# A six-stage transformer forward on Trainium2: the mixer's match on GpSimd, and every passage between stages rewritten

**Trace summary.** How to read it: one execution, slowest core, us unless ns; L and a number is a source line. 1 busy time by engine, 2 the same in 40 slices (tenths; PEclk the granted TensorE clock), 3 DMA queues, 4 the chain that set the end, 5 groups by cost and what they waited for, 6 DMA issues and landing times. The chain is left out here.

```text
span 498.5 us, 8707 instructions; the slowest of 8 cores (490.4 to 498.5 us)
## 1 busy us (share of the span) xinstructions
PE 448.4 (90%) x3187; PEld 346.2 (69%) x3187; DVE 281.8 (57%) x680; ACT 255.7 (51%) x527; POOL 159.1 (32%) x135
## 2 busy tenths in 40 slices
PE   5806999999999999999898899999889888999993
PEld 4804678667777777777665567769867776788882
DVE  4187473375555555555488788949428435444442
ACT  4462353544344344344486868775154447566661
POOL 3000475000653545599127000030009110344520
PEclk9855997899999999999999999979999889999998
DMA  7902980005599996600300000000196000456400
GB/s 192 239 24 83 235 206 1 1 1 137 150 326 274 324 288 180 175 1 1 129 0 1 0 2 0 2 0 1 31 251 148 1 9 1 112 149 181 116 1 23
DMA packets 27142, 49.81 MB, mean 100 GB/s; under 512 B 4091, under 2 KB 20068, under 8 KB 26236
## 3 DMA queue, kind: packets, MB, share of 16 engines
q1 hardware_dynamic: 27100, 49.26, 36.2%
HBM read 48.92 MB, written 0.29 MB: 99 GB/s over the span
## 5 line engine op out<-in xcount | busy, mean ns | idle before, releaser
L1112 DVE TENSOR_TENSOR ex_lo<-PS,ex_hi 128x372 bf16<-128x372 f32 x108 | 58.9, 545 | 70.7 <-ACT ex_hi L1075 70.2
L761 POOL TENSOR_TENSOR ex_ul<-ex_f 128x1536 bf16<-128x1536 f32 (+1 forms) x18 | 39.2, 2179 | 151.6 <-DMA ex_fd<-ex_down_dram 151.6
L1031 PE MATMUL PS<-ex_fd,ex_hi 128*124 128x192 bf16 x324 | 80.6, 249 | 2.5 <-DVE ex_lo L1112 2.5
L1033 PE MATMUL PS<-ex_fd,ex_lo 128*124 128x192 bf16 x324 | 80.0, 247 | 0.0
L1032 PE MATMUL PS<-ex_dl,ex_hi 128*124 128x192 bf16 x324 | 78.9, 244 | 0.0
L1075 ACT ACTIVATE ex_hi<-PS 128x372 bf16<-128x372 f32 x108 | 51.9, 481 | 38.6 <-DVE PS L1098 37.1
L1010 PE MATMUL PS<-ex_xh,ex_f 128*128 128x372 bf16 x168 | 53.6, 319 | 1.7 <-DVE ex_lo L1112 1.2
L1014 PE MATMUL PS<-ex_xr,ex_rl 128*128 128x372 bf16 x168 | 53.9, 321 | 0.0
L1013 PE MATMUL PS<-ex_xr,ex_f 128*128 128x372 bf16 x168 | 53.9, 321 | 0.0
L1012 PE MATMUL PS<-ex_xh,ex_ul 128*128 128x372 bf16 x168 | 53.8, 320 | 0.0
L1011 PE MATMUL PS<-ex_xl,ex_f 128*128 128x372 bf16 x168 | 53.7, 320 | 0.0
(11 more groups left out here) (300 smaller groups left out, 857.1 us busy)
## 6 DMA issues: line engine op xcount, KB each, us to landing
ex_f<-ex_up_dram SPq DMA_DIRECT2D x28, 384.0 KB, 8.7
ex_fd<-ex_down_dram SPq DMA_DIRECT2D x18, 576.0 KB, 10.1
ex_f<-ex_up_dram SPq DMA_DIRECT2D x10, 768.0 KB, 7.0
ex_f<-ex_up_dram SPq DMA_DIRECT2D x16, 192.0 KB, 5.2
mm_wr<-mm_wr_dram SPq DMA_DIRECT2D x1, 2304.0 KB, 15.4
mm_wi<-mm_wi_dram SPq DMA_DIRECT2D x2, 1024.0 KB, 12.5
at_w<-at_w_dram SPq DMA_DIRECT2D x4, 480.0 KB, 7.1
tok<-txt_dram SPq DMA_DIRECT2D x2, 924.0 KB, 12.8
```

The costliest lines, as they stand in the source:

```text
L761: po.tensor_tensor(self.ul[:, h, :], self.f0[:, h, :], self.high(self.f0, h, every), ALU.subtract)
L1031: pe.matmul(y, hi[:, c % NB, t], dh, start=(c == 0 and j != 1), stop=False)
L1033: ins = pe.matmul(y, lo[:, c % NB, t], dh, start=False, stop=(c == IC - 1 and j != 0))
L1112: v.tensor_tensor(lo[:, c % NB, :], up_bank(n), hi[:, c % NB, :], ALU.subtract).then_inc(lo_ready, 1)
```

**Starting point.**

- time, median of 3: 503.51 us
- profiled execution, its own time: 500.26 us
- its span on the slowest core: 498.5 us
- spans of the 8 cores: 490.4 to 498.5 us
- busy: PE / DVE / ACT / POOL: 448.4 / 281.8 / 255.7 / 159.1 us
- mean granted TensorE clock, slowest core: 0.938

**Reference program.**

```python
def _layernorm(x, axis=-1, eps=1e-05):
    m = jnp.mean(x, axis=axis, keepdims=True)
    v = jnp.var(x, axis=axis, keepdims=True)
    return (x - m) / jnp.sqrt(v + eps)
...
# the mixer (_L1_attn_ref)
    z = jax.nn.silu(_causal_dw_conv(x @ W_in, conv_w))
    ...
    p_w = jax.nn.softplus(score_scale[None, None, :] * s_raw + score_bias[None, None, :])
    p_w = jnp.clip(p_w * jnp.exp(log_tw), 0.0001, 5000.0)
    phi = k_scaled / (1.0 + jnp.abs(k_scaled)) * theta
    kvw = k5 * p_w[..., None, None]
    re = kvw * jnp.cos(phi)
    im = kvw * jnp.sin(phi)
    stack = jnp.concatenate([p_w, re.reshape(B, L, flat), im.reshape(B, L, flat)], axis=-1)
    cs = jnp.cumsum(stack, axis=1)
    ...
    match_re = (s_re * q_re + s_im * q_im) * scale
    match_im = (s_im * q_re - s_re * q_im) * scale
    ...
    out_n = _gated_rmsnorm(out_flat, x @ W_gate, gated_norm_weight)
    y_raw = jnp.einsum('blkf,kfn->blkn', out_n.reshape(B, L, K, 2 * H), W_readout)
    y_val, y_gate = jnp.split(y_raw, 2, axis=-1)
    y = (y_val * jax.nn.sigmoid(y_gate)).reshape(B, L, K * DIM_EXPAND)
    return y @ W_out
...
    h = _L0_tok_ref(x, L0_tok_W, L0_tok_b)
    h = jnp.concatenate([h, txt], axis=1)
    h = h + _L0_attn_ref(_layernorm(h, axis=-1), ...)
    h = h + _L0_ffn_ref(_layernorm(h, axis=-1), ...)     # 8 routed experts, top 2, and 2 shared ones
    h = h + _L1_attn_ref(_layernorm(h, axis=-1), ...)    # the mixer
    h = h + _L1_ffn_ref(_layernorm(h, axis=-1), ...)     # a block of its own: attention, then 8 experts, top 2
    return h
```

**Change tried.**

- Layer norm statistics: a `Spread` object, shared by all stages, is filled by VectorE at the end of a stage, tile by tile, right after the residual is added. The next `Norm` starts from it with the root (`known`); only the inner norm of the second attention still takes its own, now tile by tile.
- `Norm` copies `x0` out on ScalarE (`rows_a`) and `x1` on VectorE (`rows_b`). Activation tables are loaded ahead of their use. The dummy products of the passages are fewer: 28 to 12 or 10, 52 to 30, 24 to 8 and 8 to 5.
- The last products of an experts stage and of the mixer are ordered by row tile, and each tile has its own semaphore count. The output leaves in three DMAs within the last stage; the store phase is gone.
- The second attention's weights get the memory of the mixer's input weights and are loaded during the mixer.
- Mixer: `match` of chunks 0 to 4 goes to GpSimd, and `gated(c - 1)` stands on VectorE behind `rotate(c)` and `running(c)`. GpSimd adds up the squares of chunks 0 to 4, and TensorE reduces only that sum and the last chunk's squares (9 products, where there were 36). The third readout product of a chunk puts values and gates on the rows where they are used, so ScalarE evacuates it with one instruction for four. Bank choices and the order of `gate` and `conv(12)` change too. The first gated experts stage uses a free bank for its third product.

```diff
--- before.py
+++ after.py
@@ -306,13 +306,28 @@
                 act.activation(k.x1[0:D1, :], k.PS[0:D1, 7, 0:GT], ACT.Copy)
 
 
-class Norm:
-
-
-    def __init__(self, k, ctx, tag, src, xt, keep=None, gain=None):
-        self.k, self.src, self.xt, self.keep, self.gain = k, src, xt, keep, gain
+class Spread:
+
+
+    def __init__(self, k, ctx, tag):
         self.st = k.sb(ctx, tag + "st", [TP, NTILE * 6])
         self.mv = k.sb(ctx, tag + "mv", [TP, NTILE * 2])
+
+    def sums(self, v, src, t):
+        return v.bn_stats(self.st[:, t * 6:(t + 1) * 6], src[:, t * D:(t + 1) * D])
+
+    def aggregate(self, v, t):
+        return v.bn_aggr(self.mv[:, t * 2:t * 2 + 2], self.st[:, t * 6:t * 6 + 6])
+
+
+class Norm:
+
+
+    def __init__(self, k, ctx, tag, src, xt, keep=None, gain=None, spread=None):
+        self.k, self.src, self.xt, self.keep, self.gain = k, src, xt, keep, gain
+        self.known = spread is not None
+        self.spread = spread if self.known else Spread(k, ctx, tag)
+        self.st, self.mv = self.spread.st, self.spread.mv
...
 
     def vector(self, v, wait=None):
-        st, mv, src = self.st, self.mv, self.src
-        if wait is not None:
-            v.wait_ge(wait, NTILE)
-        for t in range(NTILE):
-            v.bn_stats(st[:, t * 6:(t + 1) * 6], src[:, t * D:(t + 1) * D]).then_inc(self.stats, 1)
-        v.wait_ge(self.stats, NTILE)
-        for t in range(NTILE):
-            v.bn_aggr(mv[:, t * 2:t * 2 + 2], st[:, t * 6:t * 6 + 6]).then_inc(self.aggr, 1)
+        mv, src = self.mv, self.src
+        if not self.known:
+            for t in range(NTILE):
+                if wait is not None:
+                    v.wait_ge(wait, t + 1)
+                self.spread.sums(v, src, t).then_inc(self.stats, 1)
+            for t in range(NTILE):
+                v.wait_ge(self.stats, t + 1)
+                self.spread.aggregate(v, t).then_inc(self.aggr, 1)
         v.wait_ge(self.sd_ready, 1)
@@ -355,41 +372,49 @@
             pe.transpose(k.PS[:, 0, j * TP:(j + 1) * TP], self.xt[:, j, 0:128], k.ident[0:TP, 0:TP])
             ins = pe.transpose(k.PS[0:D1, 1, j * TP:(j + 1) * TP], self.xt[:, j, 128:D], k.ident[0:TP, 0:TP])
         ins.then_inc(self.turned, 1)
-        k.keep_busy(pe, 8)
+        k.keep_busy(pe, 5)
         self.done(pe)
...
     def root(self, act):
-        act.wait_ge(self.aggr, NTILE)
+        if not self.known:
+            act.wait_ge(self.aggr, NTILE)
         act.activation(self.sd[:, :], self.mv[:, :].rearrange("p (t s) -> p t s", s=2)[:, :, 1], ACT.Sqrt,
                        bias=self.k.eps5[0:TP, :]).then_inc(self.sd_ready, 1)
 
-    def scalar(self, act):
+    def rows_a(self, act):
         k, gb = self.k, self.gb
-        self.root(act)
         if self.gain:
             act.wait_ge(self.gb_in, 64)
         act.wait_ge(self.turned, 1)
-        for c, (dst, n) in enumerate(((k.x0, 128), (k.x1, D1))):
-            if self.gain:
-                ins = act.activation(dst[0:n, :], k.PS[0:n, c, 0:GT], ACT.Identity,
-                                     scale=gb[0:n, 2 * c:2 * c + 1], bias=gb[0:n, 2 * c + 1:2 * c + 2])
-            else:
-                ins = act.activation(dst[0:n, :], k.PS[0:n, c, 0:GT], ACT.Copy)
-            ins.then_inc(self.x_ready, 1)
+        if self.gain:
+            act.activation(k.x0[:, :], k.PS[:, 0, 0:GT], ACT.Identity, scale=gb[:, 0:1], bias=gb[:, 1:2]).then_inc(self.x0_ready, 1)
+        else:
+            act.activation(k.x0[:, :], k.PS[:, 0, 0:GT], ACT.Copy).then_inc(self.x0_ready, 1)
+
+    def rows_b(self, v):
+        k, gb = self.k, self.gb
+        if self.gain:
+            v.wait_ge(self.gb_in, 64)
+        v.wait_ge(self.turned, 1)
+        if self.gain:
+            v.tensor_scalar(k.x1[0:D1, :], k.PS[0:D1, 1, 0:GT], gb[0:D1, 2:3], gb[0:D1, 3:4], ALU.mult, ALU.add).then_inc(self.x1_ready, 1)
+        else:
+            v.tensor_copy(k.x1[0:D1, :], k.PS[0:D1, 1, 0:GT]).then_inc(self.x1_ready, 1)
 
@@ -480,6 +505,8 @@
                 if inner:
                     outer.vector(v)
                     inner.vector(v, wait=outer.xt_ready)
+                    inner.rows_b(v)
+                    inner.done(v)
                 if smooth:
                     v.wait_ge(s["smooth_ln"], 4)
                     for c, n in enumerate((128, D1)):
@@ -548,14 +575,18 @@
                 for j in range(TPG):
                     v.wait_ge(s["y_mm"], j + 1)
                     r = resid[:, j * D:(j + 1) * D]
-                    v.tensor_tensor(r, k.PS[0:TP, SB[j], 0:D], r, ALU.add)
+                    v.tensor_tensor(r, k.PS[0:TP, SB[j], 0:D], r, ALU.add).then_inc(s["y_added"], 1)
+                    v.wait_ge(s["y_added"], j + 1)
+                    spread.sums(v, resid, j).then_inc(s["stats"], 1)
+                    v.wait_ge(s["stats"], j + 1)
+                    spread.aggregate(v, j)
 
             @block.scalar
             def _(act):
                 if inner:
-                    act.preload_act_table(ACT.Sqrt)
                     outer.root(act)
-                    inner.scalar(act)
+                    inner.root(act)
+                    inner.rows_a(act)
                 if smooth:
                     act.preload_act_table_set("natural_log_exp_and_others")
@@ -608,11 +639,12 @@
                 turned_p(NU - 1)
                 turned_out(SPG - 2)
                 turned_out(SPG - 1)
+                act.preload_act_table(ACT.Sqrt)
 
             @block.tensor
             def _(pe):
@@ -867,8 +899,11 @@
         self.after(v, ins)
         if self.n_cols > NE:
             self.after(v, v.memset(self.cwv[:, :, NE:self.n_cols], 0.5))
+        self.norm.rows_b(v)
+        v.wait_ge(self.x_high, 1)
+        v.tensor_tensor(eb.xl[:, :], k.x0[:, :], eb.xh[:, :], ALU.subtract).then_inc(self.x_low, 1)
+        self.norm.done(v)
         v.wait_ge(self.x_high, 2)
-        v.tensor_tensor(eb.xl[:, :], k.x0[:, :], eb.xh[:, :], ALU.subtract).then_inc(self.x_low, 1)
         v.tensor_tensor(eb.xr[D1:2 * D1, :], k.x1[0:D1, :], eb.xr[0:D1, :], ALU.subtract).then_inc(self.x_low, 1)
         v.wait_ge(self.l_ready, 1)
         if eb.gate_b is not None:
@@ -976,6 +1014,11 @@
                     eb.load(sp, e)
                     if sync_more and 4 <= e < 8:
                         sync_more(sp, e - 4)
+                if out is not None:
+                    for j in (0, 2):
+                        sp.wait_ge(y_added, (n_exp - 1) * TPG + j + 1)
+                        sp.dma_start(out[:, j, :], k.H[:, j * D:(j + 1) * D]).then_inc(k.stored, 16)
+                    sp.wait_ge(k.stored, 16 * TPG)
 
...
                         pe.matmul(y, hi[:, c % NB, t], dh, start=(c == 0 and j != 1), stop=False)
                         pe.matmul(y, hi[:, c % NB, t], dl[:, h, w], start=False, stop=False)
                         ins = pe.matmul(y, lo[:, c % NB, t], dh, start=False, stop=(c == IC - 1 and j != 0))
-                    ins.then_inc(down_mm, 1)
+                        if n == n_exp * IC - 1:
+                            ins.then_inc(tile_mm, 1)
+                    if n < n_exp * IC - 1:
+                        ins.then_inc(down_mm, 1)
 
                 steps = [(e, c) for e in range(n_exp) for c in range(IC)]
-                k.keep_busy(pe, 28)
+                k.keep_busy(pe, 12)
                 norm.tensor(pe)
                 router.logits(pe)
                 for n, (e, c) in enumerate(steps):
@@ -1051,9 +1098,10 @@
 
             @block.scalar
             def _(act):
-                act.preload_act_table(ACT.Sqrt)
-                norm.scalar(act)
-                norm.done(act)
+                norm.root(act)
...
                         act.wait_ge(hf_ready, n + 1)
                         after(act, down_mm, n - NB + 1)
                         act.activation(hi[:, c % NB, :], up_bank(n), ACT.Copy).then_inc(hi_ready, 1)
+                if out is None:
+                    act.preload_act_table(ACT.Sqrt)
+                else:
+                    act.wait_ge(y_added, (n_exp - 1) * TPG + 2)
...
 
                 def add(e, j):
 
-                    v.wait_ge(down_mm, (e + 1) * IC)
+                    if e < n_exp - 1:
+                        v.wait_ge(down_mm, (e + 1) * IC)
+                    else:
@@ -1114,6 +1170,15 @@
                             add(e - 1, c - 2)
                 for j in range(TPG):
                     add(n_exp - 1, j)
+                    if out is None and j > 0:
+                        v.wait_ge(y_added, (n_exp - 1) * TPG + j)
+                        spread.sums(v, k.H, j - 1).then_inc(stats, 1)
+                if out is None:
+                    v.wait_ge(y_added, n_exp * TPG)
+                    spread.sums(v, k.H, TPG - 1).then_inc(stats, 1)
+                    for j in range(TPG):
+                        v.wait_ge(stats, j + 1)
+                        spread.aggregate(v, j)
 
 
...
-        dd = sb("dd", NKC, GT)
+        dr = sb("dr", NKC, 2, GT)
```

(179 more changed lines are left out.)

131 lines of the change are left out of this document (61 added, 70 removed).

**Predicted.** A chain of small steps was taken to set the pace between stages, and one ring in the mixer loop. Passages and store -12.5 us, mixer +6 us, sum -6.5 us: 497 us, range 487 to 506.

**Outcome.** The edit cost 2.6% of the run time.

The changed kernel takes 516.81 us (median of 4 runs) against 503.15 us for the kernel before in the same session: ratio 1.0257, 95% interval 1.0217 to 1.0298. It is slower by 2.6%, where 497 us was forecast. Some executions of any of these kernels take a few per cent longer because the cores of one die have a lower granted clock; medians here include them, and every ratio leaves them out. The profiled execution spans 514.8 us on its slowest core (506.8 to 514.8), with a mean granted TensorE clock of 0.911 there, against 498.5 us and 0.938.

The account below looks back on a forecast made before the run.

Parts of the forecast that it names:

- the passages: Between stages: 2.5 us gained into first experts, 2 into mixer, 3 into second attention, 1.5 into second experts.
- the ring: Mixer chunk loop: late gating closes readout, magnitude, rotate, scan and gate into one circle, costing about 8 us.
- the length of a turn: Mixer chunk loop: 9.2 us a chunk, not 7.2: readout to magnitude's end 5.5, rotate and scan 2.7, gate 0.93.
- the strongest way to the other side: Mixer loop and passages: idling TensorE gets less clock, giving back 15 us or more, 514 us; slower by over 2%: 0.06.
- The store: End of the kernel: three DMAs inside the last stage save about 3.5 us after the last add.
- the tail of the mixer: Mixer after its chunk loop: gains about 2 us, since the last chunk's squares are summed sooner.

**Why the mechanism was seen and the time was still missed.**

**The main cause.** One reordering in the mixer made the kernel slower: VectorE gates chunk c-1 only after it has rotated and scanned chunk c. The rotation of a chunk needs a magnitude that ScalarE works out behind the readout of the chunk two before, and that readout needs the gated chunk. With the late gating these steps form a closed ring, and no work of one chunk can overlap the next around it. With the gating alone put back into its own iteration, everything else as changed, the kernel took 499.9 us instead of 516.8. The kernel before, given the late gating and nothing else, took 527.7 us, 1.0447 (1.0311 to 1.0583) times its own time. A turn, from one rotation to the next, took 13.3 and 11.8 us in the changed kernel, 8.8 with the gating put back, and 7.2 in the kernel before.

**Right: the ring, and its place.** The prediction named the ring, from the wait of the rotation and the program order. VectorE's largest wait in the changed kernel is that of the rotation for the magnitude, 23.5 us in four waits, where it was 3.2 us.

**Wrong: the length of a turn.** This is the step that failed most. The prediction gave a turn 9.2 us, with TensorE at the full clock and the readout as it stood, and so about 8 us of loss over the loop. On the slowest cores the four turns took 48.8 us, where they had taken 31.6 (the first of those was 9.5, the others near 7.2). From the first readout to the mixer's last product the time grew from 62.35 to 82.63 us, 20 us (median of four cores). The term that was too small is the one from the start of the readout to the end of the magnitude: 5.5 us in the forecast, 9.6 measured. Two things lengthen it.

- The readout was taken as it stood, 4.0 us for three products of a chunk. The third one was split by the change into twice as many instructions (the trace has 16 matmul records where there were 8; an fp32 instruction shows as two). In the kernel with 28 dummy products ahead of the readouts, which has the full clock, the readout takes 5.4 us, as 2.77 and 2.72 us with overlap. That is 1.4 us a turn.
- The clock was left out of the sum and put aside as the strongest way to the other side; it is what happened, and that rival's 514 us is close to the 516.8 measured.
The bare ring was forecast rightly. In the kernel before with the late gating alone, which keeps the old third product, three turns took 11.2, 10.75 and 12.2 us with readouts of 6.09, 5.60 and 7.04; with the 4.02 us of a readout at the full clock each of them would be 9.2.

A forecast that says "TensorE will idle a third of the time" has to put its next products at half the clock into the sum, not leave that to the range. With the 20 us that the time from the first readout grew by in place of the 8, the sum would have been about 509 us. Of the rest, 5.2 us are the passages.

**Wrong: the passages.** The prediction took 12.5 us for all passages and the store. Over four cores they came to 0.9 us into the first experts, 1.4 into the mixer, 3.8 into the second attention, 0.9 into the second experts and 0.3 at the end, 7.3 together. Two entries carry the miss.

Into the first experts I expected 2.5 us. Here the clock of single cores decides. On two of the four cores the 12 dummies ran at half the clock, 2.72 us, and held the transposes back about 1 us beyond the last normalised tile, which was ready at 93.23 us; the passage took 7.6 us there:

```profile
91.75 2.72 PE L61 MATMUL PS<-ident 128*128 128x256 bf16 x12 [1.31 <-PEq L483]
94.26 0.41 PE L372 MATMUL PS<-ident,ex_sg 124*128 124x124 f32 x1
```

On the other two the same dummies took 1.47 us and the passage 6.0:

```profile
87.97 1.47 PE L61 MATMUL PS<-ident 128*128 128x256 bf16 x12 [1.31 <-PEq L483]
```

In the kernel before, three of the four cores ran their 28 dummies at the full clock in 3.22 us and took 7.7 us for the passage; the fourth, at half the clock, took 9.7. Like for like the change saved 1.7 to 2.1 us, and the median shows 0.9 because more cores were at half the clock. Whether the fewer dummies cause that or chance does is open: the kernel with match and gating back on VectorE has the same passage, and three of its four cores took 6.0 us.

The store was the clearer error: 3.5 us expected, 0.3 measured. The profile before has the next instruction of the DMA queue 0.26 us behind the last add, so there was no boundary to save:

```profile
490.53 1.06 DVE L1088 SCALAR_TENSOR_TENSOR H<-PS,cw,H 124x192 f32<-124x192 f32 x3 [1.06 <-PE PS L1033]
491.86 0.32 SPq L1830 DMA_DIRECT2D out_dram<-H  x1
```

What the queue waited for, in the kernel before and then in the changed one (us in total, times, longest):

```profile
SPq L1826 <- DMA out_dram<-H: 5.9, 1, 5.9
```

```profile
SPq L1003 <- DMA out_dram<-H: 3.8, 1, 3.8
```

Three DMAs did shorten the landing by 2.1 us. But the changed kernel's last add ended at 508.1 us, its last DMA landed at about 512.2 (508.4 and 3.8), and the span ends at 514.8: 2.6 us follow, where the kernel before had 0.4. The program clears the stage's semaphores there, which the old store ran beside; that this is what fills the 2.6 us is read from the program and was not tried.

**Wrong: the tail of the mixer.** It was to gain 2 us. From the gating of the last chunk to the mixer's last product took 30.2 us before and 31.9 after. The reduction of the squares starts only behind the readout of chunk 4, which the ring had made late. Without the ring the new tail gained little either: it took 29.2 us in the kernel with the gating alone put back, and 30.2 with the match on VectorE as well.

**GpSimd's match.** It frees VectorE, but in the ring VectorE is mostly idle: 5.83 busy us of 20. With the order put right it costs: the kernel took 499.9 us with the match on GpSimd and 494.8 us with it on VectorE. An add is 0.97 us on GpSimd and 0.54 on VectorE, VectorE waits 1.58 us a turn for it, and its own instructions lengthen beside GpSimd's. All that is left of the change in that last kernel is worth about 2%: 0.9806 (0.9699 to 0.9913) of the kernel before. It comes from the passages and the start of the mixer: from the first readout to the mixer's last product that kernel took 63.9 us, against 62.35 before.

**Not of the change.** The end of the first attention came 2.4 us later in the changed kernel than in the profile before (median of four cores, 87.6 to 89.9 us). The kernel before with the late gating alone has that whole stretch as it was, and there it came 3.0 us later, at 90.6. So this difference is one between executions, and none of the account above rests on it.

**What to carry to other kernels.**

Before an instruction is deferred by one iteration, write down what waits for its result, all the way round to the instruction it was deferred behind: if that comes back within the same distance, the loop turns from throughput to latency, and its turn is the sum of all the steps. Count instructions again for every product whose shape changes, and price TensorE's work after a recurring wait at half the clock, as behind the 3 us waits here. A store or boundary is worth only the gap that the trace shows, not the length of its stage.

**What the runs showed of the hardware.**

VectorE and GpSimd slowed each other. With the gating in its own iteration and the match on GpSimd, a VectorE product of two SBUF tensors of 128x744 fp32 took 1.61 us and the next 1.71, instead of 0.91 to 0.93, when it started just behind one of GpSimd's sums of two SBUF tensors. In the kernel with the match on VectorE, VectorE had started first (301.29 us against 301.66); it kept 0.93, and the two GpSimd sums took 2.50 us instead of 2.08. The Trainium skill, SBUF — State Buffer, "Who interferes with whom", says that a VectorE instruction with two SBUF inputs contends with a GpSimd instruction that reads SBUF and that the one that comes second blocks; the trace agrees. With the match on GpSimd this lengthened VectorE's instructions by about 1.5 us a turn, so here the work moved to GpSimd took time from the engine that it was to relieve.
